# A new head, 24 weight places in the last image, and a last tile summed group by group, in a four-layer vision kernel

## The edit

For image 0, the input image is loaded in two halves ahead of all constants, the constants for the start are issued from ScalarE's queue, the convolution and its GELU run as two halves of 28 rows, and the features of the first half are stored by themselves. For all images TensorE reads its projection operands straight from the image instead of from copies in `stage`, and takes two tiles at a time; the 0/1 rows for the bias are cast once (`inside`). In the last image the weight ring has 24 places: 8 of `ring` and 16 that lie in `got`, filled once the last tile has been summed; four places share one landing semaphore in all images. The last tile's 36 gathers report to four semaphores, one for each group, and VectorE multiplies and sums each group for itself.

```diff
+HALF_ROWS = H // 2
+HALF_COLS = (HALF_ROWS + 2) * WP
+HALF_TILES = (HALF_COLS - WP - 1) // P // 2 * 2
+ALL_SLOTS = 24
...
+def slots_of(n):
+
+    return ALL_SLOTS if n == N - 1 else SLOTS
+
+
+def landed_of(n, i):
+
+    uses = (n * 2 * EXPERTS // SLOTS if i % slots_of(n) < SLOTS else 0) + i // slots_of(n)
+    return i % slots_of(n) // QUADS, 16 * QUADS * (uses + 1)
...
+        spare = got[:].rearrange("p s k c -> p (s k c)")
+
+        def slot(n, i):
+            k = i % slots_of(n)
+            return ring[:, k] if k < SLOTS else spare[:, (k - SLOTS) * HID:(k - SLOTS + 1) * HID]
...
 # SyncE
-                    for name in first_names:
-                        sp.dma_start(cst[name][:], io[name]).then_inc(first_landed, 16)
-                    sp.dma_start(bias_in12, io["bias_in12"]).then_inc(first_landed, 16)
-                    sp.dma_start(interior12, io["interior12"]).then_inc(first_landed, 16)
-                    load_image(0)
+                    sp.dma_start(cst["dw_w"][:], io["dw_w"]).then_inc(half_landed, 16)
+                    sp.dma_start(image[:, 0:HALF_COLS], io["xT"][0][:, 0:HALF_COLS]).then_inc(half_landed, 16)
+                    sp.dma_start(image[:, HALF_COLS:XPAD], io["xT"][0][:, HALF_COLS:XPAD]).then_inc(image_landed, 16)
                     for name in names:
                         sp.dma_start(cst[name][:], io[name]).then_inc(consts_landed, 16)
...
+                    def store_half(n, i):
+                        sp.wait_ge(feat_made, 1)
+                        sp.dma_start(feat_dram[:, ds(0, HALF_ROWS * W)], sel[:, 0:HALF_ROWS * W]).then_inc(half_stored, 16)
...
                 def load_weights(n, i):
                     g = n * 2 * EXPERTS + i
-                    if g >= SLOTS:
-                        sp.wait_ge(w_used, g - SLOTS + 1)
+                    if i % slots_of(n) < SLOTS or i >= slots_of(n):
+                        if i >= slots_of(n):
+                            sp.wait_ge(w_used, g - slots_of(n) + 1)
+                        elif g >= SLOTS:
+                            sp.wait_ge(w_used, g - SLOTS + 1)
+                    else:
+                        sp.wait_ge(sampled, TILES)
                     src = io["e_w1"] if i < EXPERTS else io["e_w2"]
                     e = i % QUADS * PERQ + i % EXPERTS // QUADS
-                    sp.dma_start(ring[:, g % SLOTS], src[ds(e * P, P), :]).then_inc(w_landed[g % SLOTS], 16)
+                    sp.dma_start(slot(n, i), src[ds(e * P, P), :]).then_inc(w_landed[landed_of(n, i)[0]], 16)
...
 # GpSimd
-                            .then_inc(gathered[t % 2], 16)
+                            .then_inc(gathered[t % 2] if t < TILES - 1 else group_gathered[k // POINTS], 16)
...
 # TensorE
-                        for i in range(POS_TILES):
-                            yield at.fill(i + 1.1)
-                            if n == i == 0:
+                        for i in range(0, POS_TILES, 2):
+                            yield at.project(i)
+                            if n == 0 and i == 0:
+                                pe.wait_ge(first_landed, 16 * (len(first_names) + 1))
+                                pe.wait_ge(half_landed, 32)
+                            if i == (HALF_TILES if n == 0 else 0):
+                                pe.wait_ge(image_landed, 16 * (n + 1))
+                            if n or i >= 4:
+                                pe.wait_ge(patch_copied, n * POS_TILES + i - 2)
+                            for h in (i, i + 1):
+                                for k, step in enumerate(CORNER):
+                                    nc.tensor.matmul(bank[h % 4][:, k * C:(k + 1) * C],
+                                                     image[:, h * P + step:(h + 1) * P + step], cst["w_in"][:],
+                                                     start=(k == 0), stop=False, skip_group_check=True)
+                            if n == 0 and i == 0:
                                 pe.wait_ge(bn_ready, 1)
-                            pe.wait_ge(staged, 2 * (n * POS_TILES + i) + 2)
...
+                                pe.wait_ge(inside_ready, 1)
+                            for h in (i, i + 1):
+                                nc.tensor.matmul(bank[h % 4][:], inside[:, h * P:(h + 1) * P], bias_parts, start=False,
+                                                 stop=True, skip_group_check=True).then_inc(projected, 1)
...
+                            group, full = landed_of(n, QUADS * i)
+                            pe.wait_ge(w_landed[group], full)
                             for q in range(QUADS):
-                                g = n * 2 * EXPERTS + QUADS * i + q
-                                pe.wait_ge(w_landed[g % SLOTS], 16 * (g // SLOTS + 1))
                                 nc.tensor.matmul(bank[0][32 * q:32 * q + 32, 0:HID],
                                                  diag[:, (q * PERQ + i) * 32:(q * PERQ + i + 1) * 32],
-                                                 ring[:, g % SLOTS, :], start=(i == 0), stop=(i == PERQ - 1),
+                                                 slot(n, QUADS * i + q), start=(i == 0), stop=(i == PERQ - 1),
...
 # ScalarE
-                    act.wait_ge(first_landed, 16 * (len(first_names) + 2))
+                    for name in first_names[1:]:
+                        act.dma_start(cst[name][:], io[name]).then_inc(first_landed, 16)
+                    act.dma_start(bias_in12, io["bias_in12"]).then_inc(first_landed, 16)
+                    act.dma_start(interior12, io["interior12"]).then_inc(first_landed, 16)
+                    act.wait_ge(first_landed, 16 * (len(first_names) + 1))
...
-                    def fill(n, i):
-                        S.copy(stage[:, i % 4], image[:, i * P:i * P + STAGE]).then_inc(staged, 1)
-                        S.copy(inside[:, i % 4], interior12[:, i * P:(i + 1) * P]).then_inc(staged, 1)
+                    S.copy(inside, interior12).then_inc(inside_ready, 1)
...
+                    def feature_half(n, h):
+                        act.wait_ge(conv_done, h + 1)
+                        act.wait_ge(bn_ready, 1)
+                        part = slice(h * HALF_ROWS * W, (h + 1) * HALF_ROWS * W)
+                        S.activation(sel[:, part], wide[:, part], ACT.Gelu, bias=bn_bias[:, 0:1], scale=bn_scale[:, 0:1])\
+                            .then_inc(feat_made, 1)
...
 # VectorE (bias_parts_and_norm holds the lines that stood ahead of the taps before)
+                            for h in range(2):
+                                half = conv3[:, h * HALF_ROWS:(h + 1) * HALF_ROWS]
+                                for k in range(9):
+                                    yield at.begin + at.tap * (9 * h + k)
+                                    if k == 0:
+                                        dve.wait_ge(image_landed if h else half_landed, 16 if h else 32)
+                                    if h == 0 and k == 2:
+                                        bias_parts_and_norm()
...
+                    def sum_group(t, s, g):
+                        dve.wait_ge(group_gathered[g], 16 * POINTS)
+                        dve.wait_ge(weights_ready, 2 * t + 2)
+                        k = slice(g * POINTS, (g + 1) * POINTS)
+                        v = got[:, s, k].rearrange("p k (q c) -> p (k q) c", q=4)
+                        w = wts[:, s, k].rearrange("p k q -> p (k q)").unsqueeze(2).to_broadcast([P, POINTS * 4, CG])
+                        bc.link(V.tensor_tensor(v, v, w, ALU.mult))
+                        ins = V.tensor_reduce(samp[:, g * CG:(g + 1) * CG],
+                                              got[:, s, k].rearrange("p k (q c) -> p c (k q)", q=4), AX.X, ALU.add)
...
+                        else:
+                            for g in range(GROUPS):
+                                yield now - (12.0, 11.7, 11.3, 0.0)[g]
+                                sum_group(t, s, g)
```

More of the change, by code:

```diff
@@ L98, in front_at @@
 def front_at(t, k):
-    return gathered_at(t - 3) + k if t else -165 + 0.2 * k
+    return gathered_at(t - 3) + k if t else -185 + 0.2 * k
 class Feed:
@@ L106, in __init__, with project, copy @@
         self.begin = self.load + (20 if n else 12)
[L107 to L112, removed]
+        self.tile = 3.6 if n else 1.3
+        self.tap = 1.6 if n else 1.7
+        self.half = self.begin + 9 * self.tap + 3
+        self.feat = self.begin + (64 * self.tap + 4 if n else self.tile * (POS_TILES + 2) + 0.1)
+    def project(self, i):
+        return self.begin + self.tile * (i + 1.1)
+    def copy(self, i):
+        return self.begin + self.tile * (i - i % 2 + 3 + 0.3 * (i % 2))
 def last_tile_of(n, j):
@@ L319, in images @@
         interior12 = xt[0:12, 0:IT].rearrange("p a c -> p (a c)")
-        stage = flat[:, 9 * C:9 * C + 4 * STAGE].rearrange("p (s k) -> p s k", s=4)
+        inside = flat[0:12, 9 * C:9 * C + POS // 2].bitcast(BF16)
         patch = ring[:, 0:4].rearrange("p s (g k c) -> p s g k c", g=GROUPS, k=4)
```

(80 more changed lines are left out.)

91 lines of the change are left out of this document (44 added, 47 removed).

## The program it belongs to

```python
# layer 0: deformable sampling
xp  = x @ w_in + b_in                              # projection, padded to 58 x 58
h   = gelu(batch_norm(depthwise_conv3x3(x) + dw_b))
offset, mask = h @ w_off + b_off, softmax(h @ w_msk + b_msk)   # 4 groups x 9 points
samp = sum over 9 points of mask * bilinear(xp, position + offset)   # 4 corners each
x = x + gamma1 * layer_norm(samp @ w_out + b_out)
x = x + gamma2 * layer_norm(gelu(x @ w_fc1 + b_fc1) @ w_fc2 + b_fc2)
# layer 1: x + conv3x3(group_norm(x)) @ W, over one whole image
# layer 2: x + q * sum(k * v), then 64 experts that each pick 8 tokens of the image:
hidden  = gelu(pooled[e] @ weight1[e])             # weight1[e]: 128 x 512 (+ bias row)
out[e]  = hidden @ weight2[e]                      # weight2[e]: 512 x 128 (+ bias row)
x = x + scatter(out[e] to the picked tokens)
# layer 3: softmax(x x^T) x within an image, then 8 routed experts, top 2 of them
```

## Where the time went without the edit

| | us |
|---|---|
| median of 3 runs (lowest, highest) | 9625.45 (9621.88, 9629.92) |
| the profiled execution: time, span | 9632.62, 9630.8 |
| GpSimd, 7056 gathers: busy; idle before them, of it by issue alone | 6689.9; 2221.9, 2149.2 |
| bias parts and batch norm ready | 15.79 |
| first gather starts | 72.93 |
| VectorE, one tile: multiply (L1342), sum (L1344), mean | 4.95, 7.93 |

### One profiled run, no edit

One profiled execution on the slowest core, in us unless ns is written; L12 is line 12 of the kernel. 1 busy time (PEld: TensorE's weight loads), 2 busy tenths in 40 slices (PEclk: granted clock), 3 DMA queues, 4 the chain that ended last, 5 costly groups with the idle time before them and its releaser, 6 DMA issues.

```text
span 9630.8 us, 104241 instructions
## 1 busy us (share of the span) xinstructions
PE 6176.6 (64%) x33916; PEld 4252.0 (44%) x33916; DVE 6235.1 (65%) x14589; ACT 2678.7 (28%) x6234; POOL 6692.4 (69%) x7062
## 2 busy tenths in 40 slices
PE   4545355776656765676567765577656765667778
PEld 3433233554335533454335543455335543355456
DVE  6777565667656666667666666567766677566424
ACT  3333221322222322322223222223223222223222
POOL 5777777777777777777777777777777777777000
PEclk7656577888778877788778887788778877788889
DMA  4444325222342225222252224322252223422220
GB/s 151 132 131 138 100 67 190 65 63 70 110 143 61 63 70 181 73 61 73 62 191 61 63 69 141 112 63 62 68 192 62 64 70 98 155 61 63 74 79 7
DMA packets 583624, 905.73 MB, mean 94 GB/s; under 512 B 154256, under 2 KB 307728, under 8 KB 581020
## 3 DMA queue, kind: packets, MB, share of 16 engines
q0 software_dynamic: 225792, 462.87, 17.0%
q1 hardware_dynamic: 357288, 436.19, 13.5%
HBM read 788.36 MB, written 97.26 MB: 92 GB/s over the span
## 4 chain that ended last, share of the span: by engine, by line
POOL 56%; issue 19%; PE 12%; DVE 9%; ACT 2%; DMA 1%; SPq 0%; POOLq 0%; DVEq 0%; ACTq 0%
POOL got L610 56%; PE bank L762 3%; DVE samp L1344 3%; DVE got L1342 2%; PE bank L751 2%; PE bank L690 2%; PE bank L955 1%; PE bank L620 1%; DMA ring<-in_e_w 0%; DVE xt L1560 0%; DVE st L1367 0%; PE back_bank L680 0%; PE bank L858 0%; ACT hT L1036 0%; DVE wide L1237 0%
## 5 line engine op out<-in xcount | busy, mean ns | idle before, releaser
L610 POOL DMA_INDIRECT got<-patch_table,idx x7056 | 6689.9, 948 | 2221.9 <-issue 2149.2
L762 PE MATMUL bank<-rows,wide 128*112 128x129 f32 (+1 forms) x11200 | 1641.5, 294 | 416.0 <-ACT wide L1168 415.6
L762 PEld LDWEIGHTS bank<-rows,wide 128*112 128x112 f32 (+1 forms) x11200 | 1505.8, 192 | 741.9 <-ACT wide L1168 508.2
L1344 DVE TENSOR_REDUCE samp<-got 128x128 f32<-128x4608 f32 x196 | 1553.8, 7928 | 6.7
L1342 DVE TENSOR_TENSOR got<-got,front_bank 128x4608 f32<-128x4608 f32 x196 | 970.3, 4950 | 649.6 <-DMA got<-patch_table,idx 648.4
L1168 ACT ACTIVATE wide<-bank 128x448 f32<-128x448 f32 (+1 forms) x1400 | 741.5, 542 | 1366.0 <-PE bank L751 1362.4
L751 PE MATMUL bank<-uq,flat 128*128 128x448 f16 (+1 forms) x2800 | 1053.6, 377 | 2.4 <-ACT uq L1056 2.4
L1560 DVE SCALAR_TENSOR_TENSOR xt<-bank,share,xt 112x128 f32<-112x128 f32 x1792 | 627.1, 350 | 312.6 <-PE bank L955 261.2
L955 PE MATMUL bank<-c_r_w,u4T 128*112 128x512 f32 x896 | 544.0, 707 | 433.7 <-DVE xt L1560 260.1
L751 PE MATMUL bank<-flat 128*128 128x448 f16 (+1 forms) x1400 | 527.6, 377 | 0.0
L638 PE MATMUL front_bank<-c_w_om,featT 128*128 128x108 f32 x392 | 108.7, 369 | 566.1 <-issue 559.3
(11 more groups left out here) (233 smaller groups left out, 9067.3 us busy)
## 6 DMA issues: line engine op xcount, KB each, us to landing
ring<-in_e_w SPq DMA_DIRECT2D x1024, 256.0 KB
got<-patch_table,idx POOLq DMA_INDIRECT x7056
patch_table<-ring SPq DMA_DIRECT2D x224, 256.0 KB, 2.7
rows<-in_xT SPq DMA_DIRECT2D x8, 1822.0 KB, 9.3
features<-sel SPq DMA_DIRECT2D x8, 1568.0 KB, 5.8
featT<-features SPq DMA_DIRECT2D x196, 64.0 KB
xin<-in_x SPq DMA_DIRECT2D x196, 64.0 KB
x_dram<-x SPq DMA_DIRECT2D x196, 64.0 KB
```

The costliest lines, as they stand in the source:

```text
L610: pool.indirect_dma_start(got[:, t % 2, k], None, table, bass.IndirectOffsetOnAxis(ap=idx[:, t % 3, k:k + 1], axis=0))\
L762: mm = nc.tensor.matmul(bank[3 + a // 2][0:TT, (a % 2) * V1:(a % 2 + 1) * V1], E[0:k, g % 4, a * TT:(a + 1) * TT], val[0:k, t, :], start=( ...
L1344: V.tensor_reduce(samp[:].rearrange("p (g c) -> p g c", g=GROUPS), got[:, s].rearrange("p (g k) (q c) -> p g c (k q)", g=GROUPS, q=4), AX. ...
```

## Measured

About level: a run takes 0.48% less time than it did.

The changed kernel takes 9576.48 us (median of 6 runs, 9575.4 to 9584.49), the kernel before beside it 9624.8 us (6 runs, 9621.88 to 9629.92): 48.3 us less, a ratio of 0.9952 with a 95% interval of 0.9939 to 0.9965. The forecast was 9576 us. The sum was right; of its three terms two were right and one had the wrong sign, and something that was in no term filled the gap.

A forecast was written before the change was run, and what follows sets the result against it. The prediction took the head before the first gather, the last tile's sum and the last image's weight transfers as each setting the end; 13 + 5 + 31 = 49 us saved gave 9576 us, range 9564 to 9592.

The forecast's parts named there:

- three terms: Savings forecast for the head (13 us), the last tile (5 us) and the last image's weights (31 us).
- Weights: Last image's expert stage: 16 matrices preloaded, 104 at 369 GB/s, 77 instead of 108 us, 31 us saved.
- strongest counter-case: Second product's transfers stay latency-paced, saving only 11 us; patch stores hold head to 5 us; 9609 us (same: 0.05).
- Head: Before the first gather: norm ready at 15.79, 26 tiles in 36.7 us, first gather near 59.5, 13 us saved.
- Last tile: Multiply and sum after the last gather's landing: 5 us saved, allowing for waits of route work and TensorE's order.
- with three groups done early: Last tile: three groups summed before the last landing, leaving only about 3.3 of 12.9 us behind it.

## Looking back

### Why the prediction was right, and the term that was wrong

**Main cause.** The 48.3 us come from two places. The 24 weight places cut the expert stage of the last image from 108.1 to 76.8 us (31.3 us in the traces; with that part alone the kernel took 34.0 us less than before). The new head (all that stands ahead of the first gather) starts the gathers at 59.3 instead of 72.9 us (with the head alone the kernel took 13.5 us less), and since GpSimd issues gathers with hardly a gap from there to the last, everything behind moves with it. The sum of the last tile by groups gave nothing.

**Weights: forecast 31, traced 31.3, for the reason given.** The prediction took 104 matrices at 369 GB/s as 74 us and 3 us for start and last round. The stage is paced by transfers, at 346 to 387 GB/s in all but its beginning. With the 16 added places left empty until the stage began, it took 88.2 us: 11.4 us of the gain are the matrices loaded ahead, the other 108.1 - 88.2 = 19.9 us are the deep ring, which keeps loads on the way while SyncE waits for places to come free (net of what the landing semaphores shared by four cost, below). The prediction's strongest counter-case, that the second product's loads stay paced by latency with 24 places as with 8, fell: they ran at 248 GB/s before and at 346 to 387 after.

**What the prediction did not see in it.** Four places share a landing semaphore now, so TensorE waits for four matrices where it took them one by one in the first product. With 8 places this costs 15.8 us: the changed kernel set back to 8 places took 122.8 us for the stage, the kernel before with the new head alone, 8 places and a semaphore each, 107.0. In the first product of the former TensorE was busy 29.0 of 59.0 us, idle between fours, at a granted clock of 0.55 of full speed (mostly the 1.2 GHz level); of the latter 41.0 of 44.2 us at 1.00 (2.4 GHz). With 24 places the clock is low too (0.58 to 0.81), but it sets little: four matrices take TensorE 1.93 us in the first product, and the transfers at 387 GB/s 2.7 us. A kernel with 24 places and a semaphore each was not run. That the net came out at 31 is right because the forecast counted bytes and not waits.

**Head: forecast 13, traced 13.6, with steps off that cancelled.** The norm was said to stay ready at 15.79; it came at 20.04, because the last constant now landed at 13.52 instead of 9.29. TensorE was said to need 1.41 us for a tile and 3 us more for a slow start, 39.7 us for 26 tiles; two tiles at a time it needed 1.26, and 34.2 us in all. Copy, store and start of the gather took 4.3 us instead of 3.6. The first gather came at 59.3, forecast 59.5. This hit is luck in part for another reason too: the start moves by a few us between executions, 70.5 and 72.9 us in the two traces with the old head, 59.2 to 61.9 us in the six with the new one.

**Last tile: forecast 5 us saved, in fact 1.2 us lost, and 1.0 us more up to the stage in the traces.** The step that failed is "with three groups done early". VectorE's fixed order has the second norm of the tile before the last ahead of the groups, and that norm waits for a product of TensorE, whose order has it among the attention of image 6, which runs beside the last image's tiles. VectorE stood idle for 8.95 us with three groups landed, then did all four in 14.1 us, where the whole sum takes 12.9. The trace of before shows the same idle time (8.96 us), so the step could have been caught there. In seven traces the sum's end lay 8.5 us (whole, four traces) or 9.6 to 9.7 us (groups, three) behind the last score product of that attention, while that product moved from 7.5 to 14.3 us behind the last gather. So the last landing was not the wait that ends last there, before the change either: the 1.5 us from the last gather's end to its landing (8884.88 to 8886.43 in the change) hid in a longer wait, since before the multiply began 3.0 us behind the last gather's end. With the groups moved ahead of that norm, the sum ended 0.4 us ahead of the last score instead of 9.7 us behind, the attention was delayed by 1.1 us, and the work behind both began 5.6 us sooner, counted from an instruction ahead of the move. The times don't show this gain: that kernel stood 45.1 us under before (95%: 29 to 62), the change 48.3 (34 to 59), and in its traced execution the attention was 7.5 us later than in the change before the moved groups began. Whether that order gains anything stays open.

**Why the total fits all the same.** The forecast was 13 + 5 + 31 = 49 us. The stretches that the change touches, and the work behind the stage, sum to 13.6 + 31.3 - 1.6 - 1.0 - 1.4 = 40.9 us in the two traces. The other 7.4 us of the 48.3 were in no term. The gathers' span is 16.3 us shorter in the trace of after; the one execution traced of before lay 7.8 us above its median, the one of after 1.1 us below, and these 8.9 us taken off the 16.3 leave just the 7.4. No run here shows that the change makes gathers faster, and none shows that it does not: their span was 8825.3 to 8832.4 us in six traces with the new feed (projection operands read straight from the image), and with the old feed 8841.9 us and, with the 24 places alone, 8832.1 us in an execution 7.8 us below its kernel's median. In sets of their own the head alone gave 13.5 and the places alone 34.0 us, each some 3 us more than its stretch in the traces; where these lie stays open. The forecast's exact hit is thus partly luck: terms 8 us too high in sum and a remainder of 7 us.

**Also open:** why the attention of image 6 ends now 7.5 and now 14.3 us behind the last gather in kernels with the same instructions up to there (the change and its version with 8 places). The lateness builds up earlier: 400 us ahead of the last gather's end the two traces run level, 50 us ahead of it they are 6.4 us apart. A spread of that size is seen in the runs of the change (four at 9575.4 to 9576.68, two at 9584.21 and 9584.49), but that these are the same thing was not tried.

### What to carry to other kernels

Before splitting work to start it earlier, look up in the trace what the engine does in the time thus won: on an in-order engine an earlier operand gains nothing if the instruction ahead waits for something later. A stage that streams weights needs enough places for the loads on the way and for the waits between use and reissue; count bytes at the full rate for the floor, and keep single landing semaphores where the ring is short (with 8 places, sharing by four cost 15.8 us here). An estimate that hits can hold errors that cancel, so set every term against its stretch in the trace.

### What the runs showed of the hardware

The span of 7056 gathers differs between executions of the same instructions: from first to last they took 8825.3 to 8832.4 us in five kernels that are the same up to the last tile (the change, with 8 places, with the late fill, with the groups early, with the whole sum), and 8825.3 to 8841.9 us over all eight traces; the median pitch differs by 2 ns (1249 to 1251 ns). No kernel was traced twice. The 16.6 us between the ends are a third of the gain under study, so differences of this size call for medians in one set, and a pair of traces has to be split by stretches before it is read.
